# The sampling loop of a deformable convolution begins with the first chunk's offsets

**Profiler page.** One profiled execution on the slowest core, in us unless ns is written; L12 is line 12 of the kernel. 1 busy time (PEld: TensorE's weight loads), 2 busy tenths in 40 slices (PEclk: granted clock), 3 DMA queues, 4 the chain that ended last, 5 costly groups with the idle time before them and its releaser, 6 DMA issues.

```text
span 246.6 us, 3933 instructions
## 1 busy us (share of the span) xinstructions
PE 204.1 (83%) x1514; PEld 120.3 (49%) x1514; DVE 167.5 (68%) x234; ACT 105.6 (43%) x193; POOL 93.1 (38%) x102
## 2 busy tenths in 40 slices
PE   0666989979899499683997997979979799998844
PEld 0324943943334356232464664646646466665620
DVE  1499969898786946508976766667666666878414
ACT  1142047300005133973968566585565855650000
POOL 9409930563019400460734336233362332720000
PEclk9999899999999889798899999999999999999987
DMA  6810000000200011010100000000000000000003
GB/s 228 215 14 0 3 0 0 4 0 3 65 20 0 6 48 39 25 48 14 41 3 0 3 1 0 3 0 3 1 0 3 0 3 0 0 4 4 3 7 86
DMA packets 7938, 5.52 MB, mean 22 GB/s; under 512 B 4727, under 2 KB 6645, under 8 KB 7913
## 3 DMA queue, kind: packets, MB, share of 16 engines
q1 hardware_dynamic: 7625, 4.30, 6.9%
q10 hardware_dynamic: 288, 0.89, 1.1%
HBM read 2.82 MB, written 0.52 MB: 14 GB/s over the span
## 4 chain that ended last, share of the span: by engine, by line
PE 63%; DVE 21%; ACT 7%; issue 4%; DMA 2%; POOL 0%; SPq 0%; DVEq 0%; ACTq 0%; POOLq 0%
PE ps L1041 21%; PE ps L1016 10%; PE ps L952 7%; DVE smp_prod L637 5%; PE ps L1003 3%; PE ps L910 3%; PE ps L1083 3%; DMA x_parts<-in_x 2%; PE ps L969 2%; PE ps L845 2%; DVE smp_prod L666 2%; PE ps L1089 2%; PE ps L992 2%; PE ps L1209 2%; DVE smp_prod L746 2%
## 5 line engine op out<-in xcount | busy, mean ns | idle before, releaser
L746 DVE TENSOR_TENSOR smp_prod<-ps,hx_selx 128x768 f32<-128x768 f32 x72 | 67.5, 955 | 20.0 <-PE ps L1016 19.5
L1041 PE MATMUL ps<-smp_prod,windows_attention 128*64 128x192 f32 (+2 forms) x512 | 55.1, 345 | 0.0
L393 POOL TENSOR_SCALAR disty<-disty 64x512 f32<-64x512 f32 (+1 forms) x24 | 13.2, 552 | 82.0 <-ACT haty L521 81.5
L1016 PE MATMUL ps<-haty,by_rows 128*128 128x256 f16 x216 | 36.6, 280 | 6.2 <-DVE smp_prod L746 5.3
L1041 PEld LDWEIGHTS ps<-smp_prod,windows_attention 128*64 128x64 f32 x512 | 33.1, 136 | 15.9 <-issue 8.6
L529 ACT ACTIVATE hx_selx<-ps 128x512 f32<-128x512 f32 x36 | 21.2, 590 | 16.8 <-PE ps L1003 16.4
L1016 PEld LDWEIGHTS ps<-haty,by_rows 128*128 128x128 f16 x216 | 17.9, 99 | 19.2 <-DVE smp_prod L746 10.2
L952 PE MATMUL ps<-conv_staged 128*108 128x512 f32 x48 | 25.3, 640 | 0.0
L398 POOL TENSOR_TENSOR haty<-disty,haty 64x512 f16<-64x512 f32 (+1 forms) x24 | 23.9, 994 | 2.0
L531 ACT ACTIVATE hx_selx<-hx_selx 128x512 f32<-128x512 f32 x36 | 22.7, 630 | 1.1
L516 ACT ACTIVATE disty<-ps 128x512 f32<-128x512 f32 (+1 forms) x24 | 12.5, 521 | 15.6 <-PE ps L992 15.3
(11 more groups left out here) (116 smaller groups left out, 286.0 us busy)
## 6 DMA issues: line engine op xcount, KB each, us to landing
x_parts<-in_x SPq DMA_DIRECT2D x2, 256.0 KB, 5.3
bcast<-in_bcast SPq DMA_DIRECT2D x2, 256.0 KB, 6.7
x2seq<-x_parts SPq DMA_DIRECT2D x2, 256.0 KB, 3.6
out<-x2seq SPq DMA_DIRECT2D x4, 128.0 KB, 2.3
vals_attw<-in_cf ACTq DMA_DIRECT2D x1, 480.0 KB, 5.8
stack_x<-x_parts SPq DMA_DIRECT2D x12, 36.0 KB
stack_y<-x_parts SPq DMA_DIRECT2D x12, 36.0 KB
stack_m<-x_parts SPq DMA_DIRECT2D x12, 36.0 KB
```

The source lines that it names most:

```text
L746: nc.vector.tensor_tensor(pairs, rows, cols.unsqueeze(1).to_broadcast([P, QUARTERS, HW]), ALU.mult).then_inc(s_mult, 1)
L1016: ins = nc.tensor.matmul(ps[:, at:at + HW], by_matrix(a, QUARTERS - 1 - k), haty[i % 2][:, p * HW:(p + 1) * HW], start=True, stop=True)
L1041: return nc.tensor.matmul(dst[:, at:at + strips * 3 * SP].rearrange("p (s k n) -> p s k n", k=3, n=SP), rows, sampled(i, ki, m, first, str ...
```

**Timings so far.**

| what | us |
|---|---|
| median of 3 runs | 248.99 (246.65 to 249.54) |
| the profiled execution, its own time | 249.1 |
| its span | 246.6 |
| PE busy | 204.1 (83%) |
| DVE busy | 167.5 (68%) |
| ACT busy | 105.6 (43%) |
| POOL busy | 93.1 (38%) |
| PE work in the chain that ended last | 63% |

**Reference program.**

```python
x = x + L0(gn(x))     # local attention over 3 x 3 neighbours, gate, projection
x = x + L1(gn(x))     # deformable convolution

def L1(x, w_om, b_om, w_dcn):            # DG = 4 groups, 9 taps
    om = conv3x3(x, w_om) + b_om         # 108 channels
    o1, o2, mask = split(om, 3, axis=1)
    offset, mask = concat([o1, o2]), sigmoid(mask)
    # py, px: each tap's place plus its offset dy, dx
    v = bilinear_samples_of(x, py, px)   # zero outside the image
    return relu(einsum('ogck,bgckhw->bohw', w_dcn, v * mask))
```

**Patch.** The loop starts once chunk 0's offsets, five of the 17 window groups and the convolution of chunk 2 are issued. The other 12 groups (`PAIRS_AT`), the convolution of chunk 3, the splitting of the offsets of chunks 2 and 3 (`PARTS_AT`) and the masks of chunk 0 are placed at steps of images 0 to 2 of the loop. The test for far offsets moves from step 3 to image 3 (`FAR`). Staging moves from POOL (three images of four) to DVE, covers 18 rows of 22, and each image has a home of its own (`homes`), as the loop's ring of products takes the old place. Chunk 0's column offsets go by ACT's DMA queue. The final product goes to PSUM bank 6, not 7. The diff, cut to its core:

```diff
@@ -64,7 +64,17 @@
 GROUPS = {True: len(INNER) // 4, False: len(PAIRROWS) // 4}
 YW = [2 * HW, 2 * HW, HW]
 MSLOT = 3 * BANK + 3 * HW
-MASKS = {0: {4: 0, 8: 1}, 1: {0: 2, 2: 3, 4: 4, 8: 5}}
+
+SIX = {0: 0, 2: 1, 4: 2, 5: 3, 6: 4, 8: 5}
+MASKS = [(0, SIX), (1, SIX), (2, {4: 0, 8: 1}), (2, {0: 2, 2: 3, 4: 4, 8: 5}), (3, {4: 0, 8: 1}),
+         (3, {0: 2, 2: 3, 4: 4, 8: 5}), (4, {}), (4, {})]
+
+EARLY = 5
+PAIRS_AT = {(0, 1): (5, 4), (0, 2): (6, 4), (0, 3): (7, 4), (0, 4): (8, 4),
+            (1, 2): (9, 6), (1, 3): (10, 6), (1, 4): (11, 4), (1, 5): (12, 4),
+            (2, 2): (13, 6), (2, 3): (14, 6), (2, 4): (15, 4), (2, 5): (16, 4)}
+PARTS_AT = {(0, m + 1): (2, m) for m in range(5)} | {(1, m + 2): (3, m) for m in range(5)}
+FAR = 3
 CHUNK, VALS, SLICES = 3, 3, 6
 SEL_Y = {1: 0, 3: 1, 7: 2}
 BLOCKS = {6: (0, 0), 7: (0, 1), 8: (1, 0)}
...
@@ -165,6 +174,10 @@
         pooled, q, chans, hidden, img, kpad, hsum, gate, att, vpad, dlog, lmax, den = (v[k] for k, _ in ATT)
         v = views(window_words, ("xs", len(PAIRROWS) * P), ("masks", 2 * MSLOT))
         xs, masks = v["xs"], v["masks"]
+
+        INSIDE = (SROWS - 2 * STRIP) * DX
+        homes = [smp[:, 0:INSIDE], smp[:, STEPS * WIDE - WIDE:][:, 0:INSIDE], xs[:, len(INNER) * P:][:, 0:INSIDE],
+                 x_words[:, N:N + INSIDE]]
         hx = sb("hx_selx", [P, HX * BANK])
         haty2 = sb("haty", [P, 2 * PAIRS * HW], fp16)
...
@@ -317,7 +330,7 @@
             for n in CONV:
                 sp.wait_ge(s_parts, n + 1)
-                for k in "xym":
+                for k in "yxm" if n else "ym":
                     row = "myx".index(k)
                     for i in range(3):
                         sp.dma_start(stack[k][i * ND:(i + 1) * ND, n * BANK:(n + 1) * BANK],
...
@@ -373,15 +386,9 @@
             def stage(j, shift):
-                at = shift * (ROWS * W)
-                rows = images(tall)[:, j, bass.ds(at, SROWS * W)].rearrange("p (r x) -> p r x", r=SROWS)
+                rows = images(tall)[:, j, bass.ds(shift * (ROWS * W), SROWS * W)].rearrange("p (r x) -> p r x", r=SROWS)
                 nc.gpsimd.tensor_tensor(staged_image(j), rows.unsqueeze(2).to_broadcast([P, SROWS, DG, W]), group_mask(SROWS),
                                         ALU.mult).then_inc(s_staged, 1)
-
-            pool.wait_ge(s_own, 1)
-            pool.wait_ge(s_tall, J)
-            for j in range(1, J):
-                stage(j, CENTER)
             def low_y(i, e, it):
...
@@ -537,22 +544,28 @@
                         hat_x(t // 2 + LEAD, it)
                     if m in SEL_Y and i + 1 < B:
                         distance_y(i + 1, SEL_Y[m], it)
-                    if m in MASKS[i % 2] and i // 2 + 1 < len(CONV):
-                        mask_out(i // 2 + 1, MASKS[i % 2][m], bank(7), it)
+                    c, slices = MASKS[i]
+                    if m in slices:
+                        mask_out(c, slices[m], it)
+                    if (i, m) in PAIRS_AT and isinstance(it, int):
+                        g, src = PAIRS_AT[i, m]
+                        if g % 2 == 0:
+                            window_out(g, it, src)
+                    if (i, m) == (0, 6) and isinstance(it, int):
+                        offsets(3)
             offsets(0)
-            for g in range(0, 8, 2):
-                window_out(g, 0)
+            window_out(0, 0, 0)
+            act.wait_ge(s_parts, 1)
+            for i in range(3):
+                act.dma_start(stack["x"][i * ND:(i + 1) * ND, 0:BANK], parts[2 * ND:3 * ND, 0, i]).then_inc(s_stack["x"][0], 16)
+            window_out(2, 0, 2)
             offsets(1)
-            for g in range(8, groups(0), 2):
-                window_out(g, 0)
-            offsets(2)
+            window_out(4, 0, 0)
             for e in range(3):
                 distance_y(0, e, 0)
                 hat_x(e, 0)
-            for k in range(SLICES):
-                mask_out(0, k, bank(k % 4), 0)
-            offsets(3)
+            offsets(2)
             sampling(0)
             act.wait_ge(s_choice, 1)
             passes = act.value_load(choice[0:1, 0:1], min_val=1, max_val=SHIFTS)
...
@@ -700,35 +711,45 @@
             for j in range(J):
                 normalise(tall[:, :].rearrange("p (j r c) -> p j r c", j=J, r=TROWS)[
                     :, j, -FIRST_ROW:-FIRST_ROW + H, :], x2, j).then_inc(s_tall, 1)
-            dve.wait_ge(s_tall, 1)
+
+            def stage(j):
+
+                dve.wait_ge(s_tall, j + 1)
+                rows = images(tall)[:, j, (ROWS * CENTER + STRIP) * W:(ROWS * CENTER + SROWS - STRIP) * W]
+                rows = rows.rearrange("p (r x) -> p r x", x=W).unsqueeze(2).to_broadcast([P, SROWS - 2 * STRIP, DG, W])
+                nc.vector.tensor_tensor(homes[j].rearrange("p (r d x) -> p r d x", d=DG, x=W), rows,
+                                        group_mask(SROWS - 2 * STRIP), ALU.mult).then_inc(s_staged, 1)
+
             dve.wait_ge(s_own, 1)
-            rows = images(tall)[:, 0, ROWS * CENTER * W:(ROWS * CENTER + SROWS) * W].rearrange("p (r x) -> p r x", r=SROWS)
-            nc.vector.tensor_tensor(staged_image(0), rows.unsqueeze(2).to_broadcast([P, SROWS, DG, W]), group_mask(SROWS),
-                                    ALU.mult).then_inc(s_staged0, 1)
-
+            for j in range(2):
+                stage(j)
             dve.wait_ge(s_x2seq, 16 * HALVES)
             dve.wait_ge(s_dup0, 2)
-            def offset_parts(n):
-
-
-                dve.wait_ge(s_om, n + 1)
-                if n >= 2:
-                    for k in "xym":
-                        dve.wait_ge(s_stack[k][n - 2], 16 * 3)
+            def offset_part(n, step):
+
                 o = om[:, n % 2 * BANK:(n % 2 + 1) * BANK]
                 part = [parts[:, n % 2, i] for i in range(3)]
-                link(nc.vector.tensor_copy(part[0], o))
-                link(nc.vector.tensor_tensor(rest, o, part[0], ALU.subtract))
-                link(nc.vector.tensor_copy(part[1], rest))
-                nc.vector.tensor_tensor(part[2], rest, part[1], ALU.subtract).then_inc(s_parts, 1)
-                nc.vector.tensor_reduce(amax[:, n:n + 1], o, AX.X, ALU.max,
-                                        apply_absolute_value=True).then_inc(s_amaxed, 1)
-
-            def window_out(g, it):
+                if step == 0:
+                    dve.wait_ge(s_om, n + 1)
+                    if n >= 2:
+                        for k in "xym":
+                            dve.wait_ge(s_stack[k][n - 2], 16 * 3)
+                    link(nc.vector.tensor_copy(part[0], o))
+                elif step == 1:
+                    link(nc.vector.tensor_tensor(rest, o, part[0], ALU.subtract))
+                elif step == 2:
+                    link(nc.vector.tensor_copy(part[1], rest))
+                elif step == 3:
+                    nc.vector.tensor_tensor(part[2], rest, part[1], ALU.subtract).then_inc(s_parts, 1)
+                else:
+                    nc.vector.tensor_reduce(amax[:, n:n + 1], o, AX.X, ALU.max,
+                                            apply_absolute_value=True).then_inc(s_amaxed, 1)
+
+            def window_out(g, it, src):
                 reach(dve, s_tr, g + 1, it)
-                nc.vector.tensor_copy(xs[:, g * BANK:(g + 1) * BANK], bank(g % 4)).then_inc(s_xsd, 1)
+                nc.vector.tensor_copy(xs[:, g * BANK:(g + 1) * BANK], bank(src)).then_inc(s_xsd, 1)
             def multiply(t, it):
...
@@ -788,22 +809,31 @@
                         values(i - 1, 2, it)
                     if m == FINAL + 1 and i:
                         accumulate(i - 1, it)
-                    if t == 3 and isinstance(it, int):
-                        farthest()
+                    if isinstance(it, int):
+                        if (i, m - 1) in PAIRS_AT:
+                            g, src = PAIRS_AT[i, m - 1]
+                            if g % 2:
+                                window_out(g, it, src)
+                        if (i, m) in PARTS_AT:
+                            offset_part(*PARTS_AT[i, m])
+                        if (i, m) == (1, 8):
+                            dve.wait_ge(s_amaxed, len(CONV))
+                            nc.vector.tensor_reduce(amax[:, len(CONV):], amax[:, 0:len(CONV)], AX.X,
+                                                    ALU.max).then_inc(s_amax, 1)
+                        if (i, m) == (FAR, 4):
+                            farthest()
                 values(B - 1, 1, it)
                 values(B - 1, 2, it)
                 accumulate(B - 1, it)
-            offset_parts(0)
-            for g in range(1, 8, 2):
-                window_out(g, 0)
-            offset_parts(1)
-            for g in range(9, groups(0), 2):
-                window_out(g, 0)
-            for n in (2, 3):
-                offset_parts(n)
-            dve.wait_ge(s_amaxed, len(CONV))
-            nc.vector.tensor_reduce(amax[:, len(CONV):], amax[:, 0:len(CONV)], AX.X, ALU.max).then_inc(s_amax, 1)
```

(176 more changed lines are left out.)

2 lines of the change are left out of this document (removed).

**Forecast.** PE was taken to bound the loop, latency the part ahead. First multiply 23 us earlier, less 14.5 us of PE work moved into the loop, leaves 8.5, less 0.5 for crowding against clock: 241 us, range 236 to 246.

**Effect.** The edit saved 4.9% of the run time.

The changed kernel took 235.74 us in the median of 10 runs (235.01 to 238.01), the kernel before 249.26 us in runs on the same chips. The ratio is 0.951, with a 95% interval of 0.9463 to 0.9557: 4.9% faster, 12.2 us by the ratio (11.0 to 13.4) and 13.5 us by the two medians. The execution that was profiled, 233.74 us, is shorter than all of the ten.

What follows compares the result with a forecast made beforehand.

Steps and rivals of the forecast that it cites:

- the direction and the mechanism: Ahead of the loop: first multiply follows chunk 0 instead of all four chunks; chance 0.74 of faster by over 2%.
- When the loop would start: Ahead of the loop: 15.5 us from chunk 0's convolution end at 75.98, first multiply near 91.5 us, some 23 us earlier.
- What the loop would pay: In the loop: convolution 6.3 us, window groups 6.9 us, with first masks about 14.5 us of PE, leaving 8.5 of 23.
- The clock: Fewer idle gaps leave fewer low-clock stretches; the small gain cancels against fuller ACT and DVE, with 0.5 us to the loss.
- PE bounds the loop, so moved work is paid in full: In the loop: PE busy 13.30 of 15 us, so nearly all of the 14.5 us moved in lies on the path.
- The crowding of images 0 to 2: First three images: in-order queues stall one another, loop stretches by 20 us rather than 15, 246 us; within 2%: chance 0.2.
- The staging: Ahead of the loop: splitting faster than the 2.80 us copy beside POOL's staging, counted within the 15.5 us allowance.

**Why the prediction was right on the whole and where it missed.**

**The main cause.** The kernel is 12 to 13.5 us faster, mainly because the loop no longer waits for all four chunks of offsets. The prediction was 241 us, 8 us less than before, with a range of 236 to 246; the median is 235.74 us, just below that range, and the ratio of 0.951 applied to the 248.99 us known beforehand is 236.8, just inside. So the direction and the mechanism held, and the gain was about 1.6 times the one forecast. From the start of the convolution to the first multiply it took 44.3 us, and now takes 21.8; the loop pays 9.2 us of these 22.5 back. With the new order alone, that is with POOL staging the images and the final product in PSUM bank 7 as before, the kernel took 238.72 us against 249.04. With chunk 3's convolution and the splitting of chunks 2 and 3 put back ahead of the loop it took 241.36 us, which is 5.6 us of the gain lost by that chain alone, with the half-clock stretch that followed PE's gap. The rest of the order's gain (the first masks, the selections laid into chunk 2's convolution, ACT's DMA queue) was not taken apart.

**When the loop would start: right, and to the tenth by luck.** The prediction allowed 15.5 us from the end of chunk 0's convolution and put the first multiply near 91.5 us; it came at 91.51. But the convolution ended at 75.07 us and not at 75.98, and the stretch took 16.4 us; the two deviations cancel. What filled it is clear: PE's own queue, with chunk 1, five window groups and half of chunk 2, up to 84.98 us, and then the first row distances, 4.12 us of them on POOL.

**What the loop would pay: wrong, and the step that failed.** The prediction charged 14.5 us of PE's work to the loop nearly in full (6.3 for a chunk's convolution, 6.9 for 12 groups of window transposes, 1.3 for the masks), and left 8.5 us of gain. The loop grew by 9.2 us, from first to last multiply. One term was mis-sized and one was left out.

First, the work itself. 6.3 and 6.9 us are shares by count of busy totals of the kernel before, 25.3 and 9.8 us. They hold stretches at half clock (the changed kernel has 23.1 us for the same 48 records), and at every switch of work the end of one record overlaps the next: a tap step is 1.02 us long in the timeline and moves the chain by 0.86. The chain of waits of the kernel before has the same work at full clock in its steady places, a tap step (L952) and a window group (L969) in turn:

```profile
90.65 0.86 PE ps L952 x2
91.51 0.44 PE ps L969 x4
```

So six tap steps are 5.2 us and twelve groups 5.3 us, and 11.8 us with the masks, whose 1.3 us no run measured apart.

Second, a term left out. The prediction spoke of the final product's move to another bank nowhere. In the kernel before, PE waited 1.6 us twice for ACT's copy of a mask slice out of the bank of the final product. With that product in bank 6 and nothing else changed, images 2 and 4 went from 15.5 to 13.8 us and the kernel took 246.14 us against 248.86, 1.0 to 5.2 us less by the interval. In the new order the bank is worth less: put back to bank 7, only image 4 grew, by 1.6 us, and the kernel took 236.69 us against 235.74, which is within the noise. 11.8 less 1.6 is 10.2, near the 9.2 measured. The sum is not closed: PE's waits of 2.0 us for DVE's window copies would come on top, and half a microsecond goes off for image 0, which in the kernel before lost that much to a half-clock stretch: with the gaps ahead of it filled it took 9.7 us for 10.2.

**The clock: right in kind, but priced at next to nothing.** The prediction let a small gain from fewer half-clock stretches cancel against crowding in images 0 and 1. In the profiled execution the kernel before had three stretches at half clock between 85 and 120 us, each of 3.4 us and behind an idle gap of PE, and two more near 24 and 240 us; the changed kernel had none before its end. PE's busy time fell by 5.5 us. That execution flatters the change: its mean granted clock was 0.995, while the median of the changed kernel's executions is 0.984, against 0.963 before. What these 0.021 are worth was not settled. With matmuls on constants laid into the three gaps of the kernel before, its median clock rose to 0.984 too and it took 247.6 us against 249.39, 0.1 to 2.5 us less by the interval; but those matmuls are 7.7 us of new work for PE. Executions of the kernel before at 0.976 or 0.977 took 247.2 us, those at 0.963 or 0.964 took 249.4; carried on to 0.984, that is an estimate of some 3.5 us, from a correlation and not from an experiment. So 1 to 4 of the 12 to 13.5 us may have come by way of the clock. The Trainium skill, TensorE: Matmul & The Clock Gate, Part 1, has PE's clock at half after idleness and at full after sustained work, with no level between; the traces agree, with 0.50 and 1.00 as the only levels of a stretch, and each stretch at 0.50 began in or just behind an idle gap of PE.

**PE bounds the loop, so moved work is paid in full: right for work without a chain.** With the 12 window groups back ahead of the loop the first multiply came 8.0 us later, the loop was 7.4 us shorter, and the kernel took 235.46 us, as the changed one with 235.74. What paid here was to move work with a long latency, not work with many matmuls.

**The crowding of images 0 to 2: it came, small.** The prediction named one way to no gain: the engines' queues would stall one another in the first three images, and the loop stretch by 20 us. Image 1 grew by 3.4 us, and PE waited 2.0 us in all for DVE's window copies; with the window groups ahead of the loop image 1 grew by 0.4.

**The staging: seen, but not priced apart.** The prediction expected faster splitting without POOL beside it. DVE's first copy and subtraction took 2.80 and 2.91 us beside POOL's staging, and 0.43 and 0.69 us in the changed kernel. With the staging on DVE as the only change the kernel before fell from 249.39 to 246.51 us; with it back on POOL the changed kernel took 237.15 us against 235.74, which four runs do not set clear of noise.

**What to carry to other kernels.**

Where a loop waits for a whole prologue, ask which of it the first pass needs, and move what is a chain of short steps over several engines; mere matmul work costs the same in either place once PE is the bound. Take the price of moved PE work from back-to-back stretches at full clock in the chain of waits, not from a busy total over a count. Look at every buffer whose name changes in a diff: a new bank for one product was worth about 1% in the old order by itself (0.4 to 2.1%), and no more than the noise in the new one.

**What the runs showed of the hardware.**

DVE and POOL slow each other, and it goes both ways. POOL's clamp of 64 x 512 values (L400) takes 0.61 us when alone, but the first one of the changed kernel took 2.33 us, while DVE's reduction (0.68 us) and its staging of an image (1.35) ran beside it up to 88.42 us. It stands in the chain ahead of the first multiply, some 1.7 us longer than alone; with the staging on POOL, so that DVE had only the subtraction and the reduction to do beside it, it took 1.05 us. Whether a later staging on DVE would have won that back to the end was not tried. The other way round, in the kernel before, DVE's copy started at 77.48 us beside POOL's staging of one image and took 2.80 us for 0.43; the subtraction started at 80.30 us beside the next one and took 2.91 us for 0.69.

These look like waits and not like slower work: the copy ended 0.29 us and the subtraction 0.54 us after the POOL instruction beside it (at 79.98 and 82.66 us), and the clamp 0.48 us after DVE's staging. With POOL's shorter staging in the changed kernel the two DVE instructions again ended 0.29 and 0.55 us after POOL's. The Trainium skill, GPSIMD Engine Reference, Key points, says that POOL shares its SBUF interfaces with DVE and that they contend with DVE instructions of a 2-port mode or with two SBUF inputs. The 2.91 us of the subtraction and the 2.33 us of the clamp beside DVE's staging agree, as both DVE instructions have two such inputs; the copy has one, and no run shows in which mode it ran.

Slow instructions can yet be worth little: copy and subtraction at 1.68 and 2.49 us for 0.43 and 0.69, 3.05 us more in all, moved the first multiply of the changed kernel by 2.2 us and its median by 1.4, which is not clear of noise.

The wait for a PSUM bank can cost twice: in two traces in which PE waited 1.6 us for the final product's bank in image 2, that of the extra matmuls and that of the staging on DVE, a half-clock stretch of 3.4 us began within 1 us of its end, and the image took 17.0 us for 15.5.
